# Loading x alone and ahead of the fills, and masking each attention batch ahead of the out tile, in a two-layer graph kernel

**Trace summary.** How to read it: one execution, slowest core, us unless ns; L and a number is a source line. 1 busy time by engine, 2 the same in 40 slices (tenths; PEclk the granted TensorE clock), 3 DMA queues, 4 the chain that set the end, 5 groups by cost and what they waited for, 6 DMA issues and landing times. The chain is left out here.

```text
span 1326.3 us, 15889 instructions
## 1 busy us (share of the span) xinstructions
PE 1092.1 (82%) x5373; PEld 771.7 (58%) x5373; DVE 577.0 (44%) x1470; ACT 269.3 (20%) x582; POOL 172.1 (13%) x155
## 2 busy tenths in 40 slices
PE   0199999999999308999999999079999999998728
PEld 0055557843443107989899898044778565655426
DVE  3498762045443403453544454464410244633354
ACT  0043222111000103332332242022011113211130
POOL 0000113000000152330330332520000000000000
PEclk9999998999999658999999999589999979987859
DMA  9300004000000454451432450640010000000012
GB/s 302 148 1 2 1 1 144 2 0 0 0 0 1 146 145 166 146 203 40 174 132 83 166 182 32 175 155 0 2 33 0 0 0 0 1 1 1 0 41 78
DMA packets 41151, 89.78 MB, mean 68 GB/s; under 512 B 10331, under 2 KB 11412, under 8 KB 41086
## 3 DMA queue, kind: packets, MB, share of 16 engines
q1 hardware_dynamic: 23858, 49.31, 10.6%
q0 software_dynamic: 15968, 37.05, 8.6%
q10 hardware_dynamic: 1260, 2.56, 0.6%
HBM read 65.46 MB, written 23.41 MB: 67 GB/s over the span
## 5 line engine op out<-in xcount | busy, mean ns | idle before, releaser
L1026 PEld LDWEIGHTS bank<-slot_c,w_sb 128*128 128x128 f32 x1536 | 177.2, 194 | 3.0 <-DVE slot_c L1065 1.2
L1026 PE MATMUL bank<-slot_c,w_sb 128*128 128x128 f32 x1536 | 177.5, 277 | 0.8 <-DVE slot_c L1065 0.8
L1056 ACT ACTIVATE hid<-bank,b_sb 128x128 f32<-128x128 f32 x192 | 70.5, 367 | 204.0 <-PE bank L1026 203.9
L970 POOL TENSOR_TENSOR w_lo<-w_sb,w_hi 128x512 fp32r<-128x512 f32 x64 | 79.9, 1282 | 220.9 <-ACT w_hi L1044 220.9
L1075 DVE CAST hid_hi<-hid 128x128 fp32r<-128x128 f32 x192 | 61.9, 322 | 54.8 <-ACT hid L1056 54.7
L495 PE MATMUL bank<-hot_pair,hot_src 125*125 125x500 bf16 x175 | 49.2, 404 | 37.7 <-DVE hot_pair L437 36.2
L1035 PE MATMUL bank<-w_hi,hid_hi 128*128 128x512 f32 x192 | 77.3, 403 | 0.0
L1035 PE MATMUL bank<-w_lo,hid_hi 128*128 128x512 f32 x192 | 75.1, 391 | 0.0
L1035 PE MATMUL bank<-w_hi,hid_lo 128*128 128x512 f32 x192 | 74.9, 390 | 0.0
L241 PE MATMUL bank<-w_kv,xn_c 128*125 128x512 f32 x160 | 73.0, 599 | 0.0
L1313 PE MATMUL bank<-xn_c,qi 128*128 128x250 f32 x320 | 69.4, 380 | 2.8 <-PEq L1218 2.8
(11 more groups left out here) (302 smaller groups left out, 1835.0 us busy)
## 6 DMA issues: line engine op xcount, KB each, us to landing
w_sb<-in_L_ffn_w POOLq DMA_DIRECT2D x12, 2048.0 KB, 11.0
w_sb<-in_L_ffn_w SPq DMA_DIRECT2D x4, 2048.0 KB, 10.6
slots_x<-zeros SPq DMA_DIRECT2D x14, 512.0 KB, 11.0
slot_r<-slots_x SPq DMA_DIRECT2D x25, 256.0 KB, 2.7
slots_y<-y_sb SPq DMA_DIRECT2D x24, 256.0 KB, 2.0
x_res<-in_x ACTq DMA_DIRECT2D x2, 1250.0 KB
out_x<-x_res SPq DMA_DIRECT2D x10, 250.0 KB
w_kv<-in_L_mix_w_qkv SPq DMA_DIRECT2D x1, 2048.0 KB, 19.6
```

What stands on the lines that cost most here:

```text
L970: nc.gpsimd.tensor_tensor(w2_lo[:, e % 2, f], w2_sb[:, e % 2, f], w2_hi[:, e % 2, f].bitcast(F32), ALU.subtract).then_inc(s_wlo, 1)
L1026: ins = nc.tensor.matmul(hid_p[:, f % 4], w1_sb[:, q, b, f * P:(f + 1) * P], slot_c[:, b], start=b == 0, stop=b == KB - 1)
L1056: nc.scalar.activation(hid[:, f], hid_p[:, f % 4], ACT.Gelu, bias=b1_sb[:, q, f:f + 1]).then_inc(s_gelu, 1)
```

**Old kernel.**

| what | value |
|---|---|
| time, median of 3 runs | 1332.86 us |
| profiled execution: time, span | 1328.49 us, 1326.3 us |
| TensorE busy | 1092.1 us (82%) |
| VectorE busy | 577.0 us (44%) |
| ScalarE busy | 269.3 us (20%) |
| x load | 2 transfers of 1250.0 KB |
| k and v weights | 1 transfer of 2048.0 KB, 19.6 us to landing |
| zero fills | 14 and 4 transfers of 512.0 KB |
| ScalarE copy of a turned tile in the tail of the attention | 0.58 us |

**Task.**

```python
edge_index = jnp.stack([src, dst])
xn = _layernorm(x, axis=-1)
x = x + _L0_gnn_ref(xn, edge_index, ...) + _L0_mix_ref(xn[None], ...)[0]
x = x + _L0_ffn_ref(_layernorm(x, axis=-1)[None], ...)[0]
xn = _layernorm(x, axis=-1)
x = x + _L1_gnn_ref(xn, ..., edge_index, ...) + _L1_mix_ref(xn[None], ...)[0]
x = x + _L1_ffn_ref(_layernorm(x, axis=-1)[None], ...)[0]
```

```python
kv = jnp.einsum('bshd,bshe->bsde', k, vw)
r = jnp.einsum('bshd,bsde->bshe', q / i, kv) * jax.nn.sigmoid(i_hat)
return r.reshape(B, S, E) @ W_out.T + b_out
```

**Change tried.** The two halves of x are each loaded as a piece of 112 partitions and one of 13. The weights for k and v and the masks are issued after x has landed, the fills after those weights; the constants change their order. VectorE takes the statistics of the first half of x ahead of the turned edges, those of the second half in window 1 of the loop, and finishes the second half's scale in window 3; ScalarE's root follows that. In the attention, VectorE masks and copies batch n ahead of the out tiles that batch n-1 completed; the normalized rows and their turns are spread differently, so that four turns instead of two come before the last out tile's work ends.

```diff
--- before.py
+++ after.py
@@ -48,6 +48,7 @@
 BATCH = 5
 BIG = 1000.0
 HALF = NT // 2
+EVEN = 112


 class Count:
@@ -334,13 +335,15 @@
                 def _(sp):
                     for n, name in enumerate(("src", "dst")):
                         sp.dma_start(edge_i[:, n], t[name].rearrange("(u e) -> u e", e=QT * TP)).then_inc(s_edges, 16)
-                    for dst, src in ((ident, t["c_ident"]), (ones, t["c_ones"]), (iota, t["c_iota"]),
-                                     (smallc, t["c_small"]), (before, t["c_before"]), (steps_c, t["c_steps"])):
+                    for dst, src in ((ident, t["c_ident"]), (ones, t["c_ones"]), (steps_c, t["c_steps"]),
+                                     (smallc, t["c_small"]), (before, t["c_before"]), (iota, t["c_iota"])):
                         sp.dma_start(dst[:], src).then_inc(s_const, 16)
+                    sp.wait_ge(s_x[1], 32)
                     sp.dma_start(w_kv[:], blocks(t["L0_mix_w_qkv"])[:, :, D:3 * D]).then_inc(s_kvw_in, 16)
                     for dst, src in ((headmask, t["c_headmask"]), (tokmask, t["c_tokmask"]), (select_f, t["c_select"])):
                         sp.dma_start(dst[:], src).then_inc(s_const2, 16)

+                    sp.wait_ge(s_kvw_in, 16)
                     sp.wait_ge(s_zero, 1)
                     fill = slots_x[0:SLOTS * SLOT].rearrange("(p a) d -> p (a d)", p=P)
                     width = 2 * D
@@ -365,6 +368,13 @@
                 def _(dve):
                     V = nc.vector
                     chain = Chain(dve, dve_n)
+
+                    def half_stats(c):
+                        dve.wait_ge(s_x[c], 32)
+                        for i in range(c * HALF, (c + 1) * HALF):
+                            ins = norm_stats(dve, 0, i)
+                        chain(ins)
+                        norm_variance(c)
                     dve.wait_ge(s_edges, 32)
                     V.tensor_copy(edge_f[:], edge_i[:]).then_inc(s_edge_f, 1)
                     dve.wait_ge(s_edge_f, 1)
@@ -377,6 +387,7 @@
                                     span[:].rearrange("u m j -> u (m j)").unsqueeze(2).to_broadcast([ROWS_E, 2 * QT, NW]),
                                     ALU.mult).then_inc(s_span, 1)

+                    half_stats(0)
                     dve.wait_ge(s_edge_t, 1)
                     turned = bank[0:TP, 0, 0:2 * STEPS].rearrange("p (m j u) -> p m j u", m=2, j=QT)
                     in_order = [a[:].rearrange("p (u j) -> p j u", j=QT) for a in (src_lo, pair)]
@@ -409,14 +420,7 @@
                     dve.wait_ge(s_spanp, 2)
                     V.tensor_copy(plan_i[:, 1:2], bank[0:NW, 1, 400:401]).then_inc(s_plan, 1)

-                    for c in range(2):
-                        dve.wait_ge(s_x[c], 16)
-                        for i in range(c * HALF, (c + 1) * HALF):
-                            ins = norm_stats(dve, 0, i)
-                        chain(ins)
-                        norm_variance(c)
-                    for c in range(2):
-                        norm_rstd(dve, chain, 0, c)
+                    norm_rstd(dve, chain, 0, 0)

                     def low_part(i):
                         dve.wait_ge(s_high, i + 1)
@@ -444,6 +448,10 @@
                                             ALU.is_equal)
                             V.tensor_scalar(hot_pair[:, SURE], iota[0:TP, :], 512.0 * w, pair[:, bass.ds(step, 1)],
                                             ALU.add, ALU.is_equal).then_inc(s_rest, 1)
+                        if w == 1:
+                            half_stats(1)
+                        if w == 3:
+                            norm_rstd(dve, chain, 0, 1)
                         if w < NT:
                             norm_row(dve, 0, w, rows0)
                         if 1 <= w <= NT:
@@ -513,12 +521,14 @@
                 @block.scalar
                 def _(act):
                     for c in range(2):
-                        act.dma_start(x_res[:, c * HALF:(c + 1) * HALF],
-                                      t["x"].rearrange("(t p) d -> p t d", p=TP)[:, c * HALF:(c + 1) * HALF]).then_inc(s_x[c], 16)
-                    for c in range(2):
-                        norm_root(act, 0, c)
-                    act.wait_ge(s_sel, 1)
+                        tiles = slice(c * HALF, (c + 1) * HALF)
+                        for rows in (slice(0, EVEN), slice(EVEN, TP)):
+                            act.dma_start(x_res[rows, tiles], t["x"].rearrange("(t p) d -> p t d", p=TP)[rows, tiles]).then_inc(s_x[c], 16)
+                    norm_root(act, 0, 0)
                     for w in range(NW):
+                        if w == 2:
+                            norm_root(act, 0, 1)
+                            act.wait_ge(s_sel, 1)
                         if w < NT:
                             act.wait_ge(s_normed, w + 1)
                             nc.scalar.copy(xn_hi[0:TP, w], rows0[:, w % 3]).then_inc(s_high, 1)
@@ -1491,6 +1501,13 @@

                         return [i for i in range(NT) if ready[i] == n]

+                    def rows_with(i):
+
+                        return {6: (0, 1), 7: (2,), 8: (3,), 9: (4,)}.get(i, ())
+
+                    def turns_with(i):
+                        return {7: (0, 1), 8: (2,), 9: (3,)}.get(i, ())
+
                     def score_bank(q):
                         return bank[0:GW, q, 0:BATCH * GW].rearrange("p (j n) -> p j n", n=GW)

@@ -1535,12 +1552,14 @@
                                 scores(n + 1)
                             for i in tiles_after(n):
                                 out_product(i)
-                                if i >= HALF + 2:
-                                    norm_turn(pe, 3, i - HALF - 2, norm_rows)
+                                for k in turns_with(i):
+                                    norm_turn(pe, 3, k, norm_rows)
                             values(n)
                         for i in tiles_after(NB):
                             out_product(i)
-                        for i in range(2, NT):
+                            for k in turns_with(i):
+                                norm_turn(pe, 3, k, norm_rows)
+                        for i in range(HALF - 1, NT):
                             norm_turn(pe, 3, i, norm_rows)

                     def r_in(n, par):
@@ -1563,20 +1582,20 @@
                             if i % HALF == HALF - 1:
                                 chain(ins)
                                 norm_variance(i // HALF)
-                            if i == HALF:
+                            if i == HALF + 1:
                                 norm_rstd(dve, chain, 3, 0)
-                            if HALF <= i:
-                                norm_row(dve, 3, i - HALF, norm_rows)
+                            for k in rows_with(i):
+                                norm_row(dve, 3, k, norm_rows)
                         for n in range(NB):
-                            for i in tiles_after(n - 1):
-                                out_tile(i)
                             dve.wait_ge(s_pm, n + 1)
                             if n >= 2:
                                 dve.wait_ge(s_r, n - 1)
                             nc.vector.tensor_tensor(pm_sb[0:GW, n % 2].rearrange("p (j n) -> p j n", n=GW), score_bank(n % 2), mask4,
                                                     ALU.mult).then_inc(s_pmc, 1)
                             nc.vector.tensor_copy(vg_sb[0:GW, n % 2], bank[0:GW, 2 + n % 2, 0:BATCH * HD]).then_inc(s_vgc, 1)
-                        for i in tiles_after(NB - 1) + tiles_after(NB):
+                            for i in tiles_after(n - 1):
+                                out_tile(i)
+                        for i in tiles_after(NB):
                             out_tile(i)
                         norm_rstd(dve, chain, 3, 1)
                         for i in range(HALF, NT):
@@ -1585,16 +1604,18 @@
                     @block.scalar
                     def _(act):
                         for n in range(NB):
+                            for i in tiles_after(n):
+                                if i == HALF:
+                                    norm_root(act, 3, 0)
+                                for k in turns_with(i):
+                                    norm_columns(act, 3, k, xn_c)
                             act.wait_ge(s_r, n + 1)
                             nc.scalar.copy(r_out(n, 0), r_in(n, 0))
                             nc.scalar.copy(r_out(n, 1), r_in(n, 1)).then_inc(s_rc, 1)
-                            for i in tiles_after(n):
-                                if i == HALF:
-                                    norm_root(act, 3, 0)
-                                if i >= HALF + 2:
-                                    norm_columns(act, 3, i - HALF - 2, xn_c)
+                        for k in turns_with(NT - 1):
+                            norm_columns(act, 3, k, xn_c)
                         norm_root(act, 3, 1)
-                        for i in range(2, NT):
```

(1 more changed line is left out.)

**Outcome.** The edit saved 3.8% of the run time.

The changed kernel takes 1281.32 us, median of four runs (1277.71 to 1283.82), beside 1332.76 us of the kernel before: a ratio of 0.9623 with a 95% interval of 0.9572 to 0.9675, or about 51 us. The forecast was 1297 us in a range of 1286 to 1311 us, so the gain was larger than the range allowed.

The account below looks back on a forecast made before the run. The load of x alone was taken to bound the kernel's start, TensorE the later windows; 24 us at the start and 12 us in attention and tail sum to 36 us, giving 1297 us, range 1286 to 1311 us.

Parts of the forecast that it names:

- 24 us for the start: Start of the kernel: loop begins 29.5 us earlier, less 5.3 us paid inside the loop, leaving 24 us.
- 12 us for the attention and its tail: Attention and what follows: 10 us from masks, 3.4 us from turns, 1.5 us of that paid back; 12 us in all.
- the attention's term: Attention: with the mask ahead of the out tile, TensorE's 12.9 us of waits in nine places give 10 us.
- The load of x bounded the start: Before the window loop: x, sharing DMA engines with weights and fills, delays everything; loading it first starts the loop 29.5 us earlier.
- The constants: Load at the start: the constants, which landed at 16.8 us, should come at 13 to 16 us.
- What is paid back in the loop: Window loop: the second half's statistics and scale, now in windows that VectorE bounds, cost 5.3 us there.
- The masks first: Attention: the mask is ready while the out product runs, where TensorE waited 12.9 us in nine places; 10 us gained.
- the clock as a risk: Granted clock: falling more often, it could take some microseconds from the gain.
- The tail: Behind the last out tile: two of eight turns go, saving 3.4 us, of which 1.5 us come back between batches.

**Why the prediction was too cautious, point by point.**

The main cause: the change is worth two separate gains, about 17 us at the start (that part alone: ratio 0.9872) and about 28 us in the attention of layer 1 (that part alone: ratio 0.9791). The forecast had 24 us for the start, which was too much, and 12 us for the attention and its tail, less than half of what came. The step that failed is the attention's term: it counted only the time that TensorE stood and waited for masks, 10 us, and put at nothing the clock that these gaps held down. The stage became 28.0 us shorter, and 15.8 us of that are TensorE's own work done at a higher clock.

**The load of x bounded the start, and the loop begins earlier: right, and nearly right in size.** Forecast was a loop that begins at 29 us, 29.5 us earlier; it begins at 30.8 instead of 58.5 us, 27.7 us earlier. The constants came at 15.7 us, within the 13 to 16 us foreseen. Sharing the DMA engines with weights and fills is what made x late: as two transfers of 125 partitions it moved 1.25 MB from 24 to 49 us in the kernel before, 50 GB/s, and 2.00 MB from 8 to 25 us, 118 GB/s, where nothing large ran beside it. The pieces were not needed: with x in whole halves instead of pieces of 112 and 13 partitions, and all else as in the change, the kernel took 1281.15 us, as with the pieces (1281.32 us). The Trainium skill, page "DMA: Bandwidth & Descriptors", section "Why a DMA increments its semaphore by 16 and not by 1", says that a transfer uses the largest number of engines up to 16 that divides the slowest dimension of both its sides, by which 125 partitions get 5 engines and 112 get 16. The traces agree: a DMA share of 0.3 with whole halves and about 0.9 with the pieces.

**What is paid back in the loop: a term that was undersized.** The loop over the 25 windows of edges now holds the second half's statistics and scale. The forecast took 5.3 us off for them, which left a net gain of 24 us. The loop became 9.1 us longer, and the net gain in the profile was 18.6 us. All 9.1 us lie ahead of window 5, which began 24.5 us into the loop before and 33.6 us into it after. Of the missing 3.8 us the window entries explain 3.6: VectorE loads two registers from the plan there, and each such load took 0.94 to 1.16 us while the zero fills ran, 0.30 us with the fills held back. In the kernel before the fills had run out by about 57 us, and the loop began at 58.5 us; now they overlap its start. Idle time of VectorE ahead of the first one-hot tile of a window that waits for no other engine, without the entry of window 0, sums to 3.15 us before and 6.76 us after. Holding the fills back until five windows were done moved these times into later windows, and the loop ended at 176.73 us all the same.

**The masks first: right about the waits, the clock left out.** VectorE now masks a batch ahead of its out tiles, which add an out product to x and take its statistics. The forecast of 10 us counted the waits of 12.9 us in nine places. They went, but the stage from the first score to the last addition fell by 28.0 us, from 110.2 to 82.2 us. Idle time of TensorE makes 12.2 us of it. The other 15.8 us are TensorE's own busy time, 96.08 to 80.26 us, at a granted clock of 1.00 of 2.4 GHz instead of 0.85. That this clock hangs on the gaps is shown by two runs. With the old order kept and the gaps filled by unused products, the stage took 96.1 us at a clock of 1.00, 14.1 us less for more work. With the start changed alone, the old attention began as early as in the changed kernel and still ran at 0.77, in 118.6 us; so it is not a matter of when the stage runs. In the trace of before two waits of 0.93 us for the mask end at 1157.65 and 1165.66 us. The clock fell to 0.50 behind the second of them, at 1167.5 us, and rose at 1174.3 us; so the mean was 1.00 from 1155 to 1165 us, 0.66 in the ten microseconds that follow, and then 1.00 again (columns: busy us and instructions of TensorE, weight loads, VectorE, ScalarE, GpSimd; clock, DMA share, GB/s):

```profile
1155.00:1165.00 10.00, 8.80 (x84) 5.96 (x83) 5.17 (x11) 1.91 (x6) 0.00 (x0) 1.00 0.01 2
1165.00:1175.00 10.00, 9.34 (x57) 6.16 (x58) 2.40 (x6) 1.27 (x4) 0.00 (x0) 0.66 0.00 0
1175.00:1185.00 10.00, 9.07 (x77) 5.62 (x76) 4.25 (x9) 1.41 (x5) 0.00 (x0) 1.00 0.01 2
```

The eight products of one out tile took 3.70 us in the full-clock stretches and 5.75 us in the stretch of 0.66. All six falls of the clock in this stage came during a wait for a mask or shortly behind one, five of them at waits of 0.93 to 1.82 us. But three of the nine waits, of 0.93 us each, were followed by no fall before the next wait, and what tells them apart is not shown. The Trainium skill, page "TensorE: Matmul & The Clock Gate", section "A second HAM failure mode: psum-queue depth-cycling", tells of a kernel in which short idle times between groups of products made the clock swing between its two levels, 1.2 and 2.4 GHz; this trace agrees, as its clock swung between 0.50 and 1.00 of 2.4 GHz with waits of about 1 us. The forecast named the clock as a risk that could take some microseconds, and so had its sign the wrong way round.

**The tail: wrong by about 3 us.** Two of eight turns (a normalized tile turned by TensorE and copied by ScalarE) were to go from behind the last out tile and give 3.4 us, with 1.5 us paid between batches. From the last addition to the gated expert's first update it was 41.7 us before and 41.3 us after. The trace shows one turn less, not two: eight copies of turned tiles follow the last addition before the change and seven after it. The last of them begins 13.85 and 12.26 us after that addition, 1.6 us sooner. TensorE waits 3.5 us in three places for normalized rows there, 1.9 us of it for the first. Of the 1.6 us only 0.4 is left in these two profiles, mostly since the gated expert's products up to the first update took 6.1 instead of 5.1 us, at a mean clock of 0.59 instead of 0.72.

**What moves the stages between, -3.8 us in the two profiles, is not laid to the change.** The same instructions there took 942.6 to 948.9 us in all eight profiles, those of the kernels before and after and of six experiments.

The mask order by itself gave 20.4 of the attention's 28.0 us in the profile (ratio 0.9828 for that edit alone). Of the remaining 7.6 us some 4.6 were lost at the opening of that run's attention, at a clock of 0.50 for 10.2 us, where its instructions are those of the changed kernel; what sets the clock there is open. What of the other 3 us is due to the scale's later place and what to the turns was not tried apart; nor was the order of the transfers tried without the new places of the statistics.

**What to carry to other kernels.**

Where a stage of many small products waits about a microsecond every few, look at its granted clock before pricing the waits: here the waits were 12.9 us and the clock cost another 14 to 16 us. On an engine that serves two others, do first what someone waits for now (the mask) and later what only has to be done in time (the out tile). When a large load is taken off the path, ask what runs beside the code that now comes sooner: small register loads in a loop were three times as slow beside the fills.

**What the hardware showed that was not expected.**

A register load from SBUF at a window's opening took 0.30 us with quiet DMA queues and 0.94 to 1.16 us while fills moved about 400 GB/s. Filling idle time of TensorE with products that nobody uses made the attention 14.1 us shorter. And with the same instructions the old attention took 110.2 us at a clock of 0.85 in one profile and 118.6 us at 0.77 in another, while the new one took 82.2 us at 1.00 in all four profiles that have it.
